# Down weights in halves with two buffers, weight visits reordered, and two gate-times-up products moved from VectorE to GpSimd

## The diff under test

The sums of the down weights take 45 column strips of 736, with one load buffer for VectorE and one for ScalarE. The rounding, clipping and combining takes 64 half-size units with two load buffers and two comb buffers; the scratch lies so that a unit's store is one run of 896 bytes per partition. Two of the three separate gate-times-up products of a round (blocks 11 and 22) move from VectorE to GpSimd, where the third was. On VectorE C11 comes ahead of the maximum of the round before. Each pair's last two weight combinations wait for the next second visit, and the visit order and slots change. At the end the transposing loads of the first two blocks of the hidden come earlier, the down weights of the first group are waited for one tile at a time, and ScalarE's scaling of the token scales comes after the first copies.

```diff
-        wds = at("wds", [128, 1024], F32, 178176)
-        comb = at("comb", [128, 7, 256], FP8, 182272)
+        wsum = [at(f"wsum{j}", [128, 736], F32, 178176 + 2944 * j) for j in range(2)]
+        wds = [at(f"wds{j}", [128, 512], F32, 178176 + 2048 * j) for j in range(2)]
+        comb = [at(f"comb{j}", [128, 7, 128], FP8, 182272 + 896 * j) for j in range(2)]
...
-                e.dma_start(out=d_wq[m][:, :, 2 * c:2 * c + 2, :],
-                            in_=comb[:].rearrange("p a (c j) -> p a c j", c=2)).then_inc(wd_out, 16)
+            def store_down(u):
+                m, c = divmod(u, 16)
+                e.wait_ge(pool_dt, 4 * (u + 1))
+                e.dma_start(out=d_wq[m][:, c, :, :], in_=comb[u % 2][:]).then_inc(wd_out[u % 2], 16)
...
@@ GpSimd, in a round
                 if r:
-                    hidden(r - 1)
-                if 30 <= r <= 61:
-                    down_weight_sums(r - 30)
+                    hidden(r - 1, 12)
                 if r >= 5:
                     hidden_row(r - 5, 1)
+                if 30 <= r <= 61:
+                    down_weight_sums(2 * r - 60)
+                    down_weight_sums(2 * r - 59)
+                hidden(r, 11)
+                hidden(r, 22)
                 add_x(r)
...
@@ VectorE, in a round
                 if r:
-                    hidden(r - 1, 22)
                     h21(r - 1)
...
                 if 30 <= r <= 61:
-                    down_round(r - 30)
-                    down_clip(r - 30)
+                    down_round(2 * r - 60)
+                    down_round(2 * r - 59)
+                    down_clip(2 * r - 60)
+                    down_clip(2 * r - 59)
+                if r == 63:
+                    q_sums(0, 1)
+                c11(r, GATE)
+                c11(r, UP)
                 if r:
                     hidden_max(r - 1)
-                c11(r, GATE)
-                c11(r, UP)
                 if n == 0 and r:
                     hidden_scale(i - 1)
                 c22(r, GATE)
                 c22(r, UP)
-                hidden(r, 11)
...
@@ ScalarE, in a round and at the end
+                silu(r, 11)
                 keep_u3(r, GATE)
                 keep_u3(r, UP)
-                silu(r, 11)
...
-            scale_rows(0)
             for dd in range(16):
                 out_keep(dd, 1, o11, y_out[0], act_s1)
...
                 out_keep(dd, 7, o22, y_out[1], act_u3)
                 if dd == 0:
...
+                    scale_rows(0)
...
@@ TensorE, down products
                     w = Wd[2 * j + h]
+                    if p == 1 and dd < 2:
+                        e.wait_ge(wd_in[2 * j + h], 16)
```

More of the change, by code:

```diff
@@ L63, in __init__ @@
             put(UP, 0, u, k)
[L64 to L68, removed]
+        for u, k in ((0, 6), (1, 7), (2, 8)):
+            put(GATE, 1, u, k, load=False)
+        for u, k, g, j in ((8, 6, 3, 9), (9, 7, 4, 10), (10, 8, 5, 11), (11, 9, 6, 4), (4, 10, 7, 5)):
+            put(UP, 0, u, k)
+            put(GATE, 1, g, j, load=False)
+        for u, k in ((5, 11), (6, 6), (7, 8)):
+            put(UP, 0, u, k)
+        for g, k, u, j in ((8, 9, 0, 7), (9, 10, 1, 11), (10, 6, 2, 9), (11, 8, 3, 10)):
             put(GATE, 1, g, k)
             put(UP, 0, u, j, keep=True)
-        for u, k in ((0, 7), (1, 9), (2, 10), (3, 11)):
+        for u, k in ((0, 7), (1, 11), (2, 9), (3, 10)):
             put(UP, 1, u, k, load=False)
-        for u, k in ((4, 9), (5, 10), (6, 11), (7, 9), (8, 10), (9, 11), (10, 10), (11, 11)):
+        for u, k in ((4, 11), (5, 9), (6, 10), (7, 11), (8, 10), (9, 11), (10, 10), (11, 11)):
             put(UP, 1, u, k)
@@ L110, in number @@
                 self.clip_no[v] = len(self.clip_no) + 1
+                self.finishes[v] = odd
+                odd = None
                 if u % 2:
                     self.pair_no[(mat, u)] = len(self.pair_no) + 1
+                    odd = v
             last[slot] = v
@@ L189, in cast_on_act @@
     return t < 6 or mat == 0 or (mat == 2 and m % 2 == 1)
[L192 to L197, removed]
+SUMS = [(736 * k, min(736, 32768 - 736 * k)) for k in range(45)]
 def build_program():
@@ L215, in build_program @@
     d_q = nc.dram_tensor("scr_q", [PAIRS, 2, 256, 2048], F16, kind="Internal").ap()
-    d_wq = nc.dram_tensor("scr_wd", [4, 128, 7, 16, 128], FP8, kind="Internal").ap()
+    d_wq = nc.dram_tensor("scr_wd", [4, 128, 16, 7, 128], FP8, kind="Internal").ap()
     plan, ring, turn_no = WeightPlan(), Ring(), turn_numbers()
-    sums = down_sums()
     cast_no, n_cast = {}, [0, 0]
@@ L253, in build_program @@
         qtr = [at(f"qtr{j}", [128, 1024], F16, 184064 + 2048 * j) for j in range(2)]
[L254 to L263 removed]
+        wsum = [at(f"wsum{j}", [128, 736], F32, 178176 + 2944 * j) for j in range(2)]
+        wds = [at(f"wds{j}", [128, 512], F32, 178176 + 2048 * j) for j in range(2)]
+        comb = [at(f"comb{j}", [128, 7, 128], FP8, 182272 + 896 * j) for j in range(2)]
+        Wd = [at(f"Wd{m}", [128, 16, 7, 128], FP8, o) for m, o in enumerate((24576, 67584, 86016, 100352))]
+        B11 = [at(f"B11_{j}", [128, 16, 256], F16, o) for j, o in enumerate((0, 114688))]
+        B12 = [at(f"B12_{j}", [128, 16, 256], F16, o) for j, o in enumerate((43008, 122880))]
+        B22 = [at(f"B22_{j}", [128, 16, 256], F16, o) for j, o in enumerate((8192, 131072))]
+        B21 = [at(f"B21_{j}", [128, 16, 256], F16, o) for j, o in enumerate((51200, 139264))]
+        T1 = [at(f"T1_{j}", [128, 16, 256], F16, o) for j, o in enumerate((16384, 147456))]
+        T2 = [at(f"T2_{j}", [128, 16, 256], F16, o) for j, o in enumerate((59392, 155648))]
         T4 = [at(f"T4_{j}", [128, 16, 256], F16, o) for j, o in enumerate((172032, 163840))]
@@ L338, in build_program @@
         act_g = {k: sem(f"act_silu{k}") for k in (11, 12, 21, 22)}
-        hid = {11: sem("dve_h11"), 12: sem("pool_h12"), 22: sem("dve_h22")}
+        hid = {k: sem(f"pool_h{k}") for k in (11, 12, 22)}
         dve_h21, dve_amax, dve_qs = sem("dve_h21"), sem("dve_amax"), sem("dve_qscale")
@@ L344, in build_program @@
         dp_out = sem("dp_out")
-        wds_in, wd_out = sem("wds_in"), sem("wd_out")
+        wds_in, wd_out = [sem(f"wds_in{j}") for j in range(2)], [sem(f"wd_out{j}") for j in range(2)]
         act_dabs, dve_dabs = sem("act_dabs"), sem("dve_dabs")
@@ L372, in wait_row @@
                     e.wait_ge(pe_turn, turn_no[(n - 3, 1)])
[L374 to L379, removed]
         block = es.enter_context(nc.Block())
@@ L440, in store_dp, with load_sum, load_down @@
                             allow_slow_non_contiguous=True).then_inc(dp_out, 16)
-            def load_down(k):
-                if k == 0:
+            def load_sum(k):
+                col, width = SUMS[k]
+                if k < 2:
                     e.wait_ge(dve_clip, 32)
-                elif k < 33:
-                    sums_done(e, k)
-                else:
[L448 to L453, removed]
-                e.dma_start(out=d_wq[m][:, :, 2 * c:2 * c + 2, :],
-                            in_=comb[:].rearrange("p a (c j) -> p a c j", c=2)).then_inc(wd_out, 16)
+                else:
+                    e.wait_ge(act_dabs if k % 2 else dve_dabs, k // 2)
+                e.dma_start(out=wsum[k % 2][:, 0:width], in_=d_wd[:, col:col + width]).then_inc(wds_in[k % 2], 16)
+            def load_down(u):
+                if u < 2:
+                    e.wait_ge(dve_dabs, 23)
+                    e.wait_ge(act_dabs, 22)
+                else:
+                    e.wait_ge(dve_dclip, u - 1)
+                e.dma_start(out=wds[u % 2][:], in_=d_wd[:, u * 512:(u + 1) * 512]).then_inc(wds_in[u % 2], 16)
+            def store_down(u):
+                m, c = divmod(u, 16)
+                e.wait_ge(pool_dt, 4 * (u + 1))
+                e.dma_start(out=d_wq[m][:, c, :, :], in_=comb[u % 2][:]).then_inc(wd_out[u % 2], 16)
             def load_wd(m, rounds):
                 e.wait_ge(pe_p[3], 2 * rounds)
-                e.wait_ge(wd_out, 16 * 8 * (m + 1))
+                for j in range(2):
+                    e.wait_ge(wd_out[j], 16 * 8 * (m + 1))
                 e.dma_start(out=Wd[m][:], in_=d_wq[m]).then_inc(wd_in[m], 16)
@@ L530, in _ @@
                         turn_x(i + 1, t)
[L531 to L535, removed]
+                if 4 <= r <= 25:
+                    load_sum(2 * r - 6)
                 if 30 <= r < 61:
-                    load_down(r + 3)
+                    load_down(2 * r - 58)
+                    load_down(2 * r - 57)
                 if r >= 5:
                     store_q(r - 5, 1)
-                if 30 <= r <= 61:
[L541 to L551, removed]
+                if r == 61 or r == 62:
+                    e.wait_ge(pe_p[3], 2 * r)
+                if r == 61:
+                    turn_b(0, 0, 0, B11, b11_in)
+                    turn_b(0, 0, 1, B12, b12_in)
+                if r == 62:
+                    turn_b(0, 1, 1, B22, b22_in)
```

(162 more changed lines are left out.)

38 lines of the change are left out of this document (16 added, 22 removed).

## The computation

```python
xn = layernorm(x)
g, v, d = xn @ Wg + bg, xn @ Wv + bv, xn @ Wd + bd
a = 0.001 + 0.998 * sigmoid(d)
attn = linear_scan(sigmoid(g) * tanh(v), a)          # h[t] = a[t]*h[t-1] + x[t]
# bitlinear(z, w): rows of z to 8-bit integers by 127/max|z|, w to -1, 0, 1 by 1/mean|w|
ffn = bitlinear(silu(bitlinear(xn, w_gate)) * bitlinear(xn, w_up), w_down)   # inner size 4096
return x + attn + ffn
```

## Where the time went without the edit

| what | us |
| --- | --- |
| time, median of 3 executions (lowest, highest) | 1887.14 (1879.83, 1965.9) |
| the profiled execution's own time | 1880.73 |
| its span on the slowest core (others from 1845.2) | 1879.2 |
| busy in the span: TensorE, VectorE, ScalarE, GpSimd | 1586.2, 1260.6, 887.8, 498.1 |
| 580 to 820: busy TensorE, VectorE, ScalarE, GpSimd | 217.49, 180.26, 161.24, 71.71 |
| 1000 to 1200: the same | 178.83, 164.47, 119.79, 96.36 |
| 1400 to 1440: TensorE busy, granted clock | 18.09, 0.77 |
| 1440 to 1480: TensorE busy, granted clock | 23.43, 0.76 |
| 1480 to 1879.2: TensorE busy, granted clock | 371.75, 0.97 |

### One profiled run, no edit

The page is one execution under the profiler, slowest core; times in us unless marked ns, Lnnn a source line. Parts: engine busy times, 40 slices in busy tenths (PEclk is TensorE's granted clock), DMA queues, the critical chain, the costliest instruction groups (busy, mean ns, idle before and its releaser), DMA issues.

```text
span 1879.2 us, 30188 instructions; the slowest of 8 cores (1845.2 to 1879.2 us)
## 1 busy us (share of the span) xinstructions
PE 1586.2 (84%) x8870; PEld 874.3 (47%) x8870; DVE 1260.6 (67%) x1798; ACT 887.8 (47%) x1232; POOL 498.1 (27%) x588
## 2 busy tenths in 40 slices
PE   5898759769588888989988988898982499999998
PEld 2343324334233333434433433343331388888887
DVE  5664568689876777777878787789754045554553
ACT  4675457446456666666756665656651200000000
POOL 0121122222112322322444454445432111101100
PEclk9998889889788999999999999999997799999999
DMA  9997566254535576666566676678679599998972
GB/s 305 296 287 213 151 196 225 89 178 155 188 63 123 102 145 133 144 142 127 105 121 149 137 150 112 131 139 155 122 144 230 108 168 169 174 197 169 180 163 80
DMA packets 316640, 298.90 MB, mean 159 GB/s; under 512 B 225088, under 2 KB 258112, under 8 KB 315968
## 3 DMA queue, kind: packets, MB, share of 16 engines
q1 hardware_dynamic: 295808, 244.39, 54.3%
q0 software_dynamic: 20096, 52.44, 14.8%
q10 hardware_dynamic: 576, 0.15, 0.0%
HBM read 177.35 MB, written 91.24 MB: 143 GB/s over the span
## 4 chain that ended last, share of the span: by engine, by line
PE 41%; DMA 20%; DVE 16%; issue 10%; POOL 5%; ACT 4%; SPq 4%; DVEq 1%; ACTq 0%; POOLq 0%
PE pb L1441 20%; PE pb L1395 14%; DMA scr_wd<-comb 9%; PE pb L1478 6%; DMA wds<-wdown 3%; SPq L467 2%; DMA xnT<-tr 2%; DVE hx L999 2%; POOL qtr L631 2%; DVE comb L847 1%; DMA slot<-wup 1%; DMA bc<-scr_dp 1%; DVE wds L840 1%; ACT H L1217 1%; DMA wast<-wattn 1%
## 5 line engine op out<-in xcount | busy, mean ns | idle before, releaser
L1395 PE MATMUL pb<-Wg,xc 128*128 128x512 fp8e4 x1792 | 482.7, 394 | 123.9 <-DVE H L872 57.9
L1395 PE MATMUL pb<-Wu,xc 128*128 128x512 fp8e4 x1792 | 476.9, 390 | 0.0
L1478 PE MATMUL pb<-xnT,Wa 128*128 128x512 bf16 x1536 | 355.9, 393 | 18.5 <-ACT sg L1271 13.4
L1395 PEld LDWEIGHTS pb<-Wg,xc 128*128 128x128 f16 x1792 | 174.6, 100 | 365.8 <-issue 183.5
L1395 PEld LDWEIGHTS pb<-Wu,xc 128*128 128x128 f16 x1792 | 179.9, 100 | 226.0 <-issue 25.7
L1441 PE MATMUL pb<-B,Wd 128*128 128x256 f16 x2048 | 233.4, 275 | 44.3 <-DVE o L945 22.5
L1217 ACT ACTIVATE H<-H,dxg 128x512 f32<-128x512 f32 x192 | 138.2, 720 | 271.3 <-DVE H L861 153.7
L631 POOL TENSOR_SCALAR qtr<-H 128x1024 f16<-128x1024 f32 x128 | 135.5, 1059 | 453.4 <-ACT H L1224 414.9
L1478 PEld LDWEIGHTS pb<-xnT,Wa 128*128 128x128 bf16 x1536 | 153.6, 101 | 206.6 <-issue 44.6
L1441 PEld LDWEIGHTS pb<-B,Wd 128*128 128x128 fp8e4 x2048 | 202.1, 99 | 70.7 <-issue 45.3
L1237 ACT ACTIVATE o<-pb 128x512 f32<-128x512 f32 x48 | 28.6, 597 | 360.2 <-PE pb L1441 351.2
(11 more groups left out here) (101 smaller groups left out, 1885.4 us busy)
## 6 DMA issues: line engine op xcount, KB each, us to landing
xin<-x SPq DMA_DIRECT2D x64, 512.0 KB, 7.1
wds<-wdown SPq DMA_DIRECT2D x64, 512.0 KB, 4.8
scr_q<-qtr SPq DMA_DIRECT2D x128, 256.0 KB, 4.3
slot<-wup SPq DMA_DIRECT2D x28, 1024.0 KB, 6.8
slot<-wgate SPq DMA_DIRECT2D x24, 1024.0 KB, 13.8
scr_hT<-hx POOLq DMA_DIRECT2D x64, 256.0 KB, 5.3
scr_hT<-xT POOLq DMA_DIRECT2D x64, 256.0 KB, 6.4
hy<-scr_hT POOLq DMA_DIRECT2D x64, 256.0 KB, 4.9
```

What stands on the lines that cost most here:

```text
L1395: mm = e.matmul(pb[bank][:], xc[i % 2][:, X_SIDE[p], c * 128:(c + 1) * 128], w[:, W_SIDE[p], c * 512:(c + 1) * 512], start=(c == 0 and p i ...
L1478: mm = e.matmul(bank[:], Wa[:, t * 1024 + c * 128:t * 1024 + (c + 1) * 128], xnT[b % 2][:, c, :], start=(c == 0), stop=(c == 7))
```

## Measured

Faster: a run takes 1.2% less time than it did.

The kernel after takes 1865.35 us as the median of four executions, against 1888.12 us for the kernel before beside it: a ratio of 0.9883, with a 95% interval of 0.9846 to 0.9921. The forecast was 1810 us. The profiled execution took 1865.97 us.

The account below looks back on a forecast made before the run. TensorE was taken to set the pace and wait for its neighbours, blocked by the down weights; 65 us from 59 rounds and about 12 us at the turn, 77 off 1887, gave 1810 us, range 1770 to 1858.

Parts of the forecast that it names:

- Rounds are long because in-order queues wait for single down-weight buffers: In the rounds, TensorE waits through queues blocked by down weights; two buffers help bring 14.2 us to 13.1, 65 us overall.
- GpSimd can take the products: In each round, GpSimd takes two multiplies at 1.53 us each, going from 7.0 us to 10.1, at worst 12.7.
- VectorE's relief helps: In each round, VectorE loses two multiplies of 0.68 us each, its work falling from 11.5 us to some 10.4.
- The turn to the down products: After the rounds, later scaling of token scales and earlier loads of transposed blocks should give about 12 us.
- The visits: Finer split of the weight visits: may give a few us more, left out of the sum.
- The other side: GpSimd releases copies late, rounds 30 to 61 grow to 15.5 us, other gains lost: 1925 us; slower by over 2%: 0.07.

## Afterwards

### Why the prediction was right in sign and wrong in size and cause

The main cause of the outcome: the change gains 26 us ahead of the rounds, and its gain within the rounds is lost to one DMA falling behind another. Each round GpSimd issues an accumulating copy (DMA adds x into the scratch of the attention output), and once in four rounds SyncE stores the token scales, 256 packets of 4 bytes. With the two products on GpSimd, that engine issues the copy behind them, and this puts it 3.7 us behind the store. DMA then crawls, and the loads and stores that the round needs come late. With the copy alone moved ahead of the products the kernel took 1801.98 us where the kernel after took 1882.84 us on the same chip; with the products on VectorE but the copy held back as late, 1874.99 us.

- *Rounds are long because in-order queues wait for single down-weight buffers; two buffers bring them from 14.2 to 13.1 us, 65 us in all.* This step failed. The waits that were read were there, but the buffer was in the main only where the crawl became visible. With the scale stores left out and the single buffers kept, the kernel before took 1812.61 us where it takes about 1888, and its rounds fell from 14.4 us (4 to 26) and 14.3 us (30 to 61) to 12.8 and 13.3. With the stores in place, the two buffers and the products on GpSimd, rounds took 14.4 and 14.5 us. With the products left on VectorE they took 13.3 and 14.0 us, so the change without the late copy gains about 33 us here, half of the 65. An average of 14.2 us a round hid that rounds differ: on the slowest core of the kernel before, rounds 4 to 26 took from 10.8 to 22.0 us, which its trace could have told.
- *GpSimd can take the products, as its round goes from 7.0 us to 10.1, or to 12.7 at worst.* The size was right: three products at about 1.28 us, two rows at 1.07, a copy issue at 0.84 and eight weight sums at 0.42 make 10.2 us. But the step failed too: the forecast weighed only the engine's work, and left out what stands behind it in the queue. Without the scale stores the kernel took 1749.87 us with the products on GpSimd and 1759.59 us with them on VectorE (on another chip), so the work itself costs next to nothing.
- *VectorE's relief helps.* No run shows this. Without the scale stores rounds 4 to 26 took 12.1 us with the products on either engine. With the stores, the kernel with the products on VectorE and all else changed took 1814.27 us, 0.9583 of the kernel before; with them on GpSimd and the copy early 1801.98 us, 0.9513, and 0.9613 on another chip. The intervals overlap. (The forecast's 10.4 us of work is a slip: 11.5 less two multiplies of 0.68 is 10.1.)
- *The turn to the down products gives about 12 us.* Not shown. From round 62 to the end the kernels take 492.5 and 484.1 us (medians of the cores), but the same kernel after took 491.7 us on another chip, and 494.1 us with the products on VectorE. ScalarE's wait for the scales stayed (21.9 us) and no longer held TensorE, which now waits 17.3 us for the down weights.
- *The visits (the passes in which the gate and up weights are read and rounded) may give a few microseconds, left out of the sum.* Mis-sized: they gave 26 us ahead of the rounds, the one clear gain. With the new visits alone the kernel before took 0.9887 of its time, against 0.9883 with the whole change, and ScalarE's wait for weights between 180 and 330 us fell from 34.8 to 0.6 us. That wait could have been read before: it was the second of all waits in that stretch.
- *The other side: GpSimd late, rounds 30 to 61 at 15.5 us, 1925 us.* (1887 and 42 make 1929.) GpSimd was indeed late, and on the slowest core these rounds took 15.4 us; but it was late because it waited 70.3 us for its stores to land, with 10.2 us of work in a round.

So the right sign was luck in part: it came from the visits, which the sum left out, and not from the rounds. It is luck in part, too, that the kernel with the products on VectorE comes near the 1810 us forecast, since some 28 us of its gain come from the visits.

The Trainium skill (DMA: Bandwidth & Descriptors, Specifications) gives 512 bytes as the least transfer for full rate, and says that below it the DMA engine does a read-modify-write. The runs agree that the 4-byte store is dear: the kernel after takes 1865.35 us with it and 1749.87 us with 13 of its 16 left out. No run has the same bytes in larger packets, so that the packet size makes it dear is not shown, and how memory works off such packets no run shows either. The Trainium skill, on the same page (Issuing engines are not separate DMA queues), says that transfers interleave on the same 16 engines whichever engine issued them; the trace agrees, since a copy issued by GpSimd and the loads issued by SyncE crawl together.

### What to carry to other kernels

Before an average wait is put down to a buffer, look at the rounds one by one: a loss in one round of four points at what that round alone does, here a store of 1 KB in 256 packets. When work moves to another engine, look at what is issued behind it in that queue, DMA starts above all, and keep the start where it was. Where the time of a change is read by stage, a gain in one stage can hide that another lost its own.

### What the runs showed of the hardware

- A store of 1 KB cost far more than its size. In packets of 4 bytes, once in four rounds, it made the kernel after 6.6% slower than the same kernel with 13 of 16 such stores left out (0.9883 of before over 0.9275).
- Its own packets are quick (9 ns in the median, all started within about 1 us). What comes behind them is slow: in the 15 us after such a store the accumulating copy's packets of 2 KB took 1.30 us on average, elsewhere 0.26 us (kernel after, slowest core). With the copy issued ahead of the store it was 0.32 and 0.28 us.
- Its cost depends on what follows. With the accumulating copy issued 2.5 us ahead of it the next round took 13.0 us, with the copy 3.7 us behind it one of the next two rounds took 20.6 us. The cost shows where something waits for a transfer: after the store of round 28 of the kernel after, rounds 28 and 29 took 12.4 and 11.9 us, and round 30, the first to wait for down weights loaded behind that store, 20.6 us (13.0 with the store left out).
- The chips differ: the kernel before took 1880 to 1901 us on most and 1919 to 1932 us on one, where the kernel with the products on VectorE and no such stores still took 1759.59 us. What that comes from was not tried.
